# Four accumulators in the dense expert stages, one load per chunk of offsets, and three edits in the neighbourhood attention

**Trace summary.** The page is one execution under the profiler, slowest core; times in us unless marked ns, Lnnn a source line. Parts: engine busy times, 40 slices in busy tenths (PEclk is TensorE's granted clock), DMA queues, the critical chain, the costliest instruction groups (busy, mean ns, idle before and its releaser), DMA issues.

```text
span 761.2 us, 11501 instructions
## 1 busy us (share of the span) xinstructions
PE 663.0 (87%) x4121; PEld 363.1 (48%) x4121; DVE 425.1 (56%) x709; ACT 279.8 (37%) x516; POOL 267.0 (35%) x204
## 2 busy tenths in 40 slices
PE   8973999889998889976579998999649688999996
PEld 4442888443334423333334434233313447888884
DVE  3025999343336443459989955333639464545452
ACT  1125500035661356546540004566270224454540
POOL 5000565210002310249939943000105225666641
PEclk9985999999999999999999999999969899999999
DMA  7465400104330054112000010523000338777734
GB/s 229 111 137 123 162 1 1 55 2 121 98 83 8 22 124 111 53 53 76 21 1 0 1 55 1 139 79 101 0 1 0 87 90 302 243 232 241 232 106 88
DMA packets 45396, 68.28 MB, mean 90 GB/s; under 512 B 12432, under 2 KB 33552, under 8 KB 45216
## 3 DMA queue, kind: packets, MB, share of 16 engines
q1 hardware_dynamic: 38688, 62.14, 28.6%
q0 software_dynamic: 2496, 3.84, 1.5%
q10 hardware_dynamic: 4160, 1.62, 0.9%
HBM read 58.79 MB, written 13.51 MB: 95 GB/s over the span
## 4 chain that ended last, share of the span: by engine, by line
PE 52%; DVE 24%; DMA 7%; issue 6%; POOL 6%; ACT 3%; SPq 1%; ACTq 1%; DVEq 0%; POOLq 0%
PE psall L932 11%; PE psall L938 10%; PE psall L1172 7%; DVE ARENA L1581 5%; DVE ARENA L1613 4%; PE psall L996 4%; PE psall L1194 4%; POOL RSTD L610 3%; POOL ARENA L669 2%; PE psall L1161 2%; DVE ARENA L1478 2%; PE psall L1011 2%; PE psall L1127 2%; PE psall L894 1%; DMA HWTT<-gate_scratch 1%
## 5 line engine op out<-in xcount | busy, mean ns | idle before, releaser
L610 POOL TENSOR_TENSOR RSTD<-VEPS,NEGHALF 128x8 f32<-128x8 f32 x16 | 26.0, 1644 | 210.5 <-DVE VEPS L1248 201.9
L718 ACT ACTIVATE GELT<-psall,B 128x512 f32<-128x512 f32 x96 | 58.4, 687 | 66.2 <-PE psall L932 66.2
L711 ACT ACTIVATE SQ<-psall 128x512 f32<-128x512 f32 x16 | 9.6, 597 | 183.4 <-PE psall L894 183.4
L932 PE MATMUL psall<-Z,EW 64*128 64x512 f32 x256 | 67.0, 642 | 0.6 <-ACT GELT L718 0.4
L1172 PE MATMUL psall<-ARENA 64*128 64x128 f32 x468 | 62.4, 280 | 2.0 <-DMA ARENA<-w_rows 1.2
L1689 DVE TENSOR_TENSOR ARENA<-ARENA,psall 128x512 f32<-128x512 f32 x39 | 26.8, 688 | 60.9 <-ACT ARENA L862 60.9
L880 PE MATMUL psall<-CST 128*128 128x512 f32 x124 | 59.9, 630 | 0.0
L1172 PEld LDWEIGHTS psall<-ARENA 64*128 64x128 f32 x468 | 55.0, 187 | 4.9 <-ACT ARENA L845 2.3
L669 POOL TENSOR_TENSOR ARENA<-ARENA 128x1024 f32<-128x1024 f32 x21 | 50.5, 2404 | 17.7 <-DVE ARENA L1613 16.4
L694 POOL DMA_INDIRECT GZ<-z_rows,ROWS x39 | 37.8, 970 | 52.9 <-PE psall L1161 28.2
L1613 DVE TENSOR_TENSOR ARENA<-ARENA,psall 128x1024 f32<-128x1024 f32 x48 | 54.4, 1208 | 3.2 <-ACT psall L796 3.2
(11 more groups left out here) (252 smaller groups left out, 1224.0 us busy)
## 6 DMA issues: line engine op xcount, KB each, us to landing
ARENA<-w_rows SPq DMA_DIRECT2D x39, 576.0 KB
HWTT<-gate_scratch SPq DMA_DIRECT2D x24, 256.0 KB, 3.9
XC<-gate_scratch SPq DMA_DIRECT2D x24, 256.0 KB, 4.1
EW<-in_experts SPq DMA_DIRECT2D x24, 128.5 KB, 3.6
w_rows<-in_swiglu SPq DMA_DIRECT2D x2, 1536.0 KB
z_rows<-ARENA SPq DMA_DIRECT2D x4, 512.0 KB, 5.4
ARENA<-v_scratch SPq DMA_DIRECT2D x32, 55.0 KB
conv_scratch<-ARENA SPq DMA_DIRECT2D x32, 54.0 KB
```

Of the source, the lines that this page charges most:

```text
L610: pool.tensor_tensor(RSTD[:, gs], VEPS[:, gs], NEGHALF[:, gs], ALU.pow).then_inc(S["ln_rstd"], 1)
L718: act.activation(GEL[u % 8], PS[u % 4][:], ACT.Gelu, bias=B1[:, bass.ds(i * 8 + (m * 16 + (u // 8) * 2 + chunk), 1)]).then_inc(S["gelu_don ...
L932: nc.tensor.matmul(PS[2 * chunk + hf][:], half(w1, hf)[:, chunk * P:(chunk + 1) * P], half(blk(Z, b), hf), start=True, stop=True).then_inc ...
```

**Starting point.**

| what | value |
|---|---|
| time, median of 3 runs (lowest to highest) | 764.53 us (763.32 to 765.0) |
| profiled execution: time, span | 763.04 us, 761.2 us |
| mean granted TensorE clock | 0.955 |
| TensorE matmul (PE), busy | 663.0 us, 87% |
| VectorE (DVE), busy | 425.1 us, 56% |
| ScalarE (ACT), busy | 279.8 us, 37% |
| GpSimd (POOL), busy | 267.0 us, 35% |
| chain that ended last: PE, DVE, DMA, issue, POOL | 52%, 24%, 7%, 6%, 6% |

**Reference program.**

```python
# block 0, mixer: 3x3 convolutions give offsets and tap weights for each head and pixel,
# the values are sampled bilinearly at the shifted taps
# blocks 0 to 2, experts (block 1 has a layer norm of its own in front)
for e in range(E):
    h = jax.nn.gelu(xf @ W1[e] + b1[e], approximate=False)
    out = out + w_dense[:, e:e + 1] * (h @ W2[e] + b2[e])
# block 2, mixer
att = jax.nn.softmax(jnp.einsum('bgpc,bgpkc->bgpk', query, key), axis=-1)   # k: 49 window positions
out = jnp.einsum('bgpk,bgpkc->bgpc', att, value)
```

**Modification.** The projections of the two experts of a pair go to four banks (4 to 7) in place of two, and TensorE first waits, for the second expert of the first pair, until the gates that pass through banks 6 and 7 have been copied out. Each chunk of offsets comes in by one load of 64 partitions in place of four loads of 16. In the attention the first products wait for the first query half alone; ScalarE copies the second half behind the first key; three filling matmuls stand ahead of the score sums; a small exponential stands ahead of the first one that is needed; the maximum is taken over four banks at once, then two, then combined with two pairwise maxima.

```diff
-        FREE = NB
+        FREE = 2 * NB
...
-                for h in range(ch * HEADS // 2, (ch + 1) * HEADS // 2):
-                    sp.dma_start(OFF[16 * h:16 * h + 16].rearrange("p r x -> p (r x)"),
-                                 dram(conv_d, h * 16 * RAW_PER_HEAD * HPIX,
-                                      [[RAW_PER_HEAD * HPIX, 16], [1, RAW_PER_HEAD * HPIX]])).then_inc(S["off_loaded"], 16)
-
-            sp.wait_ge(S["off_loaded"], 16 * HEADS)
+                sp.dma_start(OFF[C * ch:C * (ch + 1)].rearrange("p r x -> p (r x)"),
+                             dram(conv_d, ch * C * RAW_PER_HEAD * HPIX,
+                                  [[RAW_PER_HEAD * HPIX, C], [1, RAW_PER_HEAD * HPIX]])).then_inc(S["off_loaded"], 16)
+
+            sp.wait_ge(S["off_loaded"], 16 * 2)
...
-            pool.wait_ge(S["q_done"], 2)
             for at, t in enumerate(POOL_T):
+                if at < 2:
+                    pool.wait_ge(S["q_done"], at + 1)
...
-            for j in range(2):
-                act.wait_ge(S["q_ready"], j + 1)
-                act.activation(QA[j].rearrange("p a x -> p (a x)"), PS[6 + j][:], ACT.Copy).then_inc(S["q_done"], 1)
             act.wait_ge(S["kv_done"], 2)
             act.wait_ge(S["mw_loaded"], 32)
             for at, t in enumerate(POOL_T):
+                if at < 2:
+                    assert t % 2 == at
+                    act.wait_ge(S["q_ready"], at + 1)
+                    act.activation(QA[at].rearrange("p a x -> p (a x)"), PS[6 + at][:], ACT.Copy).then_inc(S["q_done"], 1)
...
+            act.activation(WARM[:, 3:4], CST[0:1, 0:1], ACT.Exp)
             act.wait_ge(S["scratch_stored"], 64)
...
-                            mm = nc.tensor.matmul(PS[4 + b][hf * C:(hf + 1) * C, :],
+                            mm = nc.tensor.matmul(PS[4 + 2 * slot + b][hf * C:(hf + 1) * C, :],
...
                             pe.wait_ge(S["y_used"], i * 4 + (16 * m + 2 * e + b + 1))
+                            if first and e == 1:
+                                pe.wait_ge(S["wts_ready"], 2 * m + b + 1)
                             project(e, b)
...
+            idle_turns(3, 5)
             for q in range(NKG):
...
-                dve.scalar_tensor_tensor(YG[b], PS[4 + b][:], bias, blk(GR[slot], b), ALU.add, ALU.mult).then_inc(S["y_used"], 1)
+                dve.scalar_tensor_tensor(YG[b], PS[4 + 2 * slot + b][:], bias, blk(GR[slot], b), ALU.add, ALU.mult).then_inc(S["y_used"], 1)
...
-            dve.wait_ge(S["q_done"], 2)
...
+                if t < 2:
+                    dve.wait_ge(S["q_done"], t + 1)
...
-            for q in range(7):
-                dve.wait_ge(S["sprod_used"], min(2 * q + 2, NKG))
-                if q < 6:
-                    ch.mark(dve.tensor_reduce(MX[:, q, :], PS[q][:].rearrange("p (k x) -> p x k", x=QUART), AX.X, ALU.max))
-                else:
-                    ch.mark(dve.tensor_copy(MX[:, q, :], PS[q][:, 0:QUART]))
+            for n, (q0, q1) in enumerate(((0, 4), (4, 6))):
+                dve.wait_ge(S["sprod_used"], 2 * q1)
+                ch.mark(dve.tensor_reduce(MX[:, 5 + n, :], PSA[:, q0 * BLK:q1 * BLK].rearrange("p (k x) -> p x k", x=QUART),
+                                          AX.X, ALU.max))
             ch.settle()
-            ch.link(dve.tensor_reduce(SMX, MX.rearrange("p q x -> p x q"), AX.X, ALU.max))
-            ch.settle()
+            ch.link(dve.tensor_tensor(SMX, MX[:, 5, :], MX[:, 6, :], ALU.max))
+            dve.wait_ge(S["sprod_used"], NKG)
+            ch.link(dve.tensor_tensor(SMX, SMX, PS[6][:, 0:QUART], ALU.max))
```

More of the change, by code:

```diff
@@ L186, in program @@
         GATE = sb("GATE", [P, GT * E])
-        WARM = sb("WARM", [1, 3])
+        WARM = sb("WARM", [1, 4])
         WTS = sb("WTS", [2 * E, COLS])
@@ L745, in _ @@
                                bias=CB[:, chunk:chunk + 1]).then_inc(S["co_done"], 1)
-            act.wait_ge(S["off_loaded"], 16 * HEADS)
+            act.wait_ge(S["off_loaded"], 16 * 2)
             act.wait_ge(S["mw_ready"], 13)
@@ L1450, in _ @@
             dve.tensor_scalar(FARI[:], FAR[0:1, 1:2], REACH / PX, None, ALU.is_gt).then_inc(S["far_known"], 1)
-            dve.wait_ge(S["off_loaded"], 16 * HEADS)
+            dve.wait_ge(S["off_loaded"], 16 * 2)
             first = HYS[:, 0, :]
```

**Forecast.** The prediction took TensorE to set the pace in the dense stages and VectorE to bound the attention's products. Its terms, 1.2 + 0.6 + 1.5 + 0.9 + 1.0 = 5.2 us, led from 764.5 to 759.3 us, range 756.5 to 762.3.

**Outcome.** Run time went down by 1.1%.

The changed kernel takes 756.5 us, the median of seven runs (753.71 to 759.56), against 764.35 us for the kernel before in the same seven rounds (763.32 to 765.2). The ratio is 0.9893, 95% interval 0.9877 to 0.991: between 6.9 and 9.4 us faster. The execution that was profiled took 753.74 us and stands at the fast end of the seven.

The account below looks back on a forecast made before the run.

Parts of the forecast that it names:

- The step that failed: Last offset load on the chain, 7.69 us: same bytes, only the issue of three loads ahead of it goes, 0.6 us.
- Accumulators: Start of dense stages: TensorE projects one block more ahead of the gates; 0.6 us each in blocks 0 and 2.
- The start of the attention: Attention products: VectorE starts one product (0.67 us) earlier and the wait of about 0.9 us goes, 1.5 us together.
- The maxima: Attention: the reduction of 0.91 us and a copy become two small maxima, saving 0.9 us.
- The table load: Attention, between maximum and exponentials: load of 1.28 us goes, partly hidden under the next bank's subtraction; 1.0 us counted.
- What follows passes this on: After the attention's exponentials: the value products, then GpSimd's tail, pass on all the earlier gains; no size of its own.
- The feared slower way: Offset loads: one of 64 partitions at half the rate of four overlapping, 7.7 us more, 767.6 us; slower chance 0.04.

**Why the prediction was right in the direction and wrong in the size.**

The main cause of the outcome, the largest single piece of the gain and nearly all of the miss, is the place that a load of the offsets writes. The kernel before brought in each chunk of offsets by four loads into 16 neighbouring partitions each; the rows of the second chunk took 6.8 us, 130 GB/s. One load into 64 partitions takes 4.4 us, 201 GB/s, and the offsets come 4.5 us earlier. The whole gain is 7.85 us (764.35 to 756.5). With the four loads put back into the changed kernel it takes 760.31 us; with four loads that each write every fourth of the 64 partitions, 756.27 us. The mixer of block 0 shows the same: 146.9 to 147.2 us in the three kernels with neighbouring partitions, 142.4 to 143.0 in the four with the 64 in one load or every fourth of them, at a mean granted clock of 0.92 or 0.93 in all seven. So this is about half of the gain; the accumulators and the attention, which the prediction had about right, give the other half.

- **The forecast was 759.3 us and the time 756.5 us, at the lower edge of the range.** All parts went the way that was forecast; one was counted as 0.6 us and measured 4.5 us.
- **The step that failed: "The bytes are the same; only the issue of three loads ahead of it goes", 0.6 us.** The bytes are the same, the rate is not. From GpSimd's reciprocal root in the first layer norm to VectorE's first use of the offsets the kernel before takes 53.8 us and the changed one 49.3, 4.5 us less. Of these, 2.0 us are gained before the second chunk's loads are issued (the first of them 55.60 - 10.78 = 44.8 us after the root before, the one load 53.38 - 10.52 = 42.9 after), because the slow loads of the first chunk stand on the queue ahead of the second chunk's stores: that issue came at 44.8 to 45.1 us in every kernel with neighbouring partitions and at 42.9 in every other; and 2.5 us in the second chunk's own loads (64.57 - 55.60 = 9.0 us against 6.4). Neither part comes from the number of loads: four loads of every fourth partition, issued one after another on the same queue, reach the first use at 49.2 us. Nor does it come from the rows read: four loads of neighbouring partitions that read every fourth row are at 53.6 us, and four of every fourth partition that read neighbouring rows at 49.2.
- **The sign of that step could have been read ahead.** The chain of the kernel before had 7.69 us for a load of 0.22 MB, and the four loads' rows came in at 130 GB/s with the DMA engines busy for 0.9 of the time. The stores just ahead of them had moved 192 GB/s at a DMA share of 0.65 (52 to 54 us). The prediction took the length as given by the bytes and did not compare the rates.
- **Accumulators, 0.6, 0 and 0.6 us: right.** From the store of the gates to the first hidden layer of the next pair block 0 takes 10.08 us before and 9.37 after, block 1 10.58 and 10.47, block 2 10.07 and 9.32: 0.7, 0.1 and 0.75 us. The next pair's weights end the wait now, 0.84 us of it in block 0 and 0.78 in block 2, as the prediction said.
- **The start of the attention, 1.5 us: right.** From the layer norm's root to the end of the products it takes 55.91 us before and 54.21 after, 1.7 us less. The wait for the first score sum was 1.05 us in the trace, where 0.9 was counted. The mean granted clock over the first 9.5 us of the products was 0.68 before and 1.00 after.
- **The maxima, 0.9 us: right.** From the first reduction to the end of the negated maximum: 5.08 us before, 4.13 after.
- **The table load, 1.0 us: too much.** From the start of the negated maximum to the first value product it is 3.37 us before and 2.83 after, 0.5 us less. More of the 1.28 us lay under TensorE's subtraction than was counted: ScalarE now waits 0.63 us for it after the first exponential. Nor is the 0.5 us the table load's alone, as the mean granted clock in this stretch was 0.76 before and 1.00 after. Two other runs have it at 0.50 (1.2 GHz), one with the table load in this place (the loads of the offsets alone changed) and one without (the four loads put back): both take 3.98 us, and ScalarE, without the load, waits 1.53 us for TensorE. There the load lay wholly under the subtraction.
- **What follows passes this on: right.** From the first value product to the next layer norm's root it is 72.02 us before and 72.00 after.
- **The feared slower way** was that one load of 64 partitions would run at half the rate of four that overlap. It is the other way round: the four neighbouring loads ran at about two thirds of the rate of the one, 130 against 201 GB/s.
- **What was not forecast is the scatter.** The traces of one run each differ by 9.3 us, the medians by 7.85. The changed kernel's seven runs spread over 5.9 us, with mean granted clocks from 0.947 to 0.962. One stage shows the effect: block 0's experts took 76.32 us at a mean granted clock of 0.98 in the changed kernel's profiled run, and 77.60 us at 0.96 in the kernel with four loads of every fourth partition, whose instructions there are the same. Why the clock falls more often in one run than in the next was not tried.

The offsets alone, put into the kernel before, gave 1.0 to 4.3 us over the whole program, less than the 4.5 us at the landing; in its profiled run the landing was 4.1 us earlier and block 0's experts lost 0.6 us at a lower clock (0.96 for 0.98). So the 4.5 us are shown for the landing and, as 4.2 us, for the mixer of block 0; for the whole program they are shown only within that scatter, as 1.0 to 4.3 us when the loads alone were changed and about 4.6 us when they alone were put back.

**What to carry to other kernels.**

When the length of a transfer stands on the chain, work out its rate before calling it bound by its bytes, and compare it with that of others on the same queue. Work it out from the packets' starts and ends, as stretches that are short against a packet mislead. Here a load split into 16 neighbouring partitions each ran at about two thirds of the rate of the same rows in one load, and taking every fourth partition was as good as one load; the price of several loads in a row was not their number. A slow load also holds what stands behind it on its queue, here 2.0 of the 4.5 us.

**What was not expected of the hardware.**

- The place written sets the rate of a load: the second chunk's rows came in at 130 to 135 GB/s by four loads of 16 neighbouring partitions, and at 189 to 205 GB/s with 64 partitions in one load or every fourth of them in each of four, with the same bytes and the same row length.
- Slow loads hold the issue of later transfers on the same queue: the longest issue of a store was 1081 to 1357 ns with loads of neighbouring partitions and 496 ns with loads of every fourth partition, although issuing one of these itself takes longer (582 ns in the median against 412). With one load of 64 partitions it was 814 ns.
